# Plain fp32 instead of the three-product split for two K-tiles of layer 1, in every group of tiles 1 to 3

### What is the reference?

```python
e = jnp.stack([tbl_0[ids[:, 0]], ..., tbl_38[ids[:, 38]]], axis=1)   # 512 x 39 x 16

X0 = inputs
Xi = inputs
for W in weights:                       # W0: (39*39, 128), W1: (39*128, 128)
    mi = Xi.shape[1]
    z = jnp.einsum('bmd,bnd->bdmn', X0, Xi)
    z = z.reshape(z.shape[0], z.shape[1], M0 * mi)
    Xi = jnp.einsum('bdp,po->bod', z, W)
    res.append(Xi)
...
z = jnp.sum(jnp.concatenate(res, axis=1), axis=-1)      # 512 x 256

h = jnp.concatenate([z, dense_ctx], axis=1)
h = jnp.maximum(h @ W_top1 + b_top1, 0.0)
h = jnp.maximum(h @ W_top2 + b_top2, 0.0)
y = h @ W_top3
```

### Which lines change?

In tiles 1 to 3 (`q >= GROUPS`) a step was plain in K-tiles 1 and 3 of the groups that `early(q)` names, which are the last groups of tiles 1 and 2. Now K-tiles 1 and 3 are plain in every group of tiles 1 to 3. Tile 0 is as before. What each engine does in a plain step, and the counts that its semaphores wait for, follow from `plain(n)`.

```diff
@@ -96,7 +96,7 @@
     q, k = step(n)
     if k == KT - 1:
         return False
-    return n % PLAIN_EVERY == PLAIN_EVERY - 1 if q < GROUPS else early(q) and k in PLAIN_EARLY
+    return n % PLAIN_EVERY == PLAIN_EVERY - 1 if q < GROUPS else k in PLAIN_EARLY
```

### Where does the old version spend its time?

The page is one execution under the profiler, slowest core; times in us unless marked ns, Lnnn a source line. Parts: engine busy times, 40 slices in busy tenths (PEclk is TensorE's granted clock), DMA queues, the critical chain, the costliest instruction groups (busy, mean ns, idle before and its releaser), DMA issues. The chain is left out here.

```text
span 308.0 us, 3796 instructions
## 1 busy us (share of the span) xinstructions
PE 228.8 (74%) x1240; PEld 167.5 (54%) x1240; DVE 196.0 (64%) x306; ACT 171.3 (56%) x281; POOL 153.3 (50%) x160
## 2 busy tenths in 40 slices
PE   0710000259997975999983999999499999999697
PEld 0300000225553633988862666886377788887496
DVE  2250000569998735699969799987969796876200
ACT  1210000488887797366678478668656766466503
POOL 5777777777777787777777777730000000000000
PEclk9999999999999899799998699999989999999999
DMA  5980000000000000000000000000000000000000
GB/s 124 409 308 7 7 7 6 5 6 6 11 7 6 6 6 8 7 10 6 7 6 9 6 7 9 6 4 2 0 0 2 2 0 2 0 0 2 0 2 0
DMA packets 7866, 7.88 MB, mean 26 GB/s; under 512 B 4061, under 2 KB 6685, under 8 KB 7720
## 3 DMA queue, kind: packets, MB, share of 16 engines
q1 hardware_dynamic: 2856, 6.36, 5.7%
q0 software_dynamic: 4992, 1.29, 3.9%
HBM read 7.64 MB, written 0.00 MB: 25 GB/s over the span
## 5 line engine op out<-in xcount | busy, mean ns | idle before, releaser
L342 POOL DMA_INDIRECT emb<-in_tbl,ids x156 | 153.1, 982 | 49.9 <-issue 47.2
L550 DVE TENSOR_TENSOR pairs<-bank,left 128x512 f32<-128x512 f32 (+1 forms) x112 | 76.6, 685 | 22.6 <-PE bank L705 16.9
L381 ACT CAST pairs_hi<-pairs 128x512 fp32r<-128x512 f32 (+1 forms) x104 | 65.0, 625 | 19.0 <-DVE pairs L550 17.3
L563 DVE TENSOR_TENSOR pairs_lo<-pairs,pairs_hi 128x512 fp32r<-128x512 f32 x88 | 60.1, 683 | 2.3 <-ACT pairs_hi L381 1.9
L395 ACT COPY z_sb<-bank 128x320 f32<-128x320 f32 x64 | 44.6, 724 | 21.7 <-PE bank L758 21.3
L768 PEld LDWEIGHTS bank<-z_sb,w 128*128 128x128 f32 x312 | 43.4, 200 | 6.6 <-ACT z_sb L395 2.0
L758 PE MATMUL bank<-diag,x_sb 128*128 128x320 f32 x128 | 44.1, 439 | 2.9 <-ACT z_sb L395 2.9
L768 PE MATMUL bank<-z_sb,w 128*128 128x128 f32 x312 | 44.9, 286 | 0.8 <-ACT z_sb L395 0.8
L726 PE MATMUL bank<-pairs_hi,w_lo 128*128 128x512 f32 x68 | 40.5, 596 | 0.0
L705 PE MATMUL bank<-parts_t,sel 117*128 117x512 bf16 x96 | 35.5, 393 | 3.7 <-DVE parts_t L536 3.4
L682 PE MATMUL bank<-ident,parts 128*117 128x128 bf16 x64 | 5.3, 247 | 43.3 <-DVE parts L530 43.0
(11 more groups left out here) (73 smaller groups left out, 264.9 us busy)
## 6 DMA issues: line engine op xcount, KB each, us to landing
emb<-in_tbl,ids POOLq DMA_INDIRECT x156, 2.3
w<-in_w SPq DMA_DIRECT2D x1, 2496.0 KB, 12.8
wt<-in_wt SPq DMA_DIRECT2D x2, 512.0 KB, 13.5
w0f<-in_w0f SPq DMA_DIRECT2D x1, 448.0 KB, 4.6
w0f_mirror<-in_w0f_mirror SPq DMA_DIRECT2D x1, 448.0 KB, 5.3
w<-in_w SPq DMA_DIRECT2D x1, 448.0 KB, 6.0
w_mirror<-in_w_mirror SPq DMA_DIRECT2D x1, 448.0 KB, 6.8
sel_first<-in_sel_first SPq DMA_DIRECT2D x1, 409.5 KB
```

What stands on the lines that cost most here:

```text
L342: nc.gpsimd.indirect_dma_start(out=emb[:, t, f * D:(f + 1) * D], out_offset=None, in_=A[f"tbl_{f}"], in_offset=bass.IndirectOffsetOnAxis(a ...
L381: nc.scalar.copy(pairs_hi[n % PRING][0:r, :], pairs[n % PRING][0:r, :]).then_inc(s_pairs_hi, 1)
L550: nc.vector.tensor_tensor(pairs[n % PRING][0:r, :], sel_bank("right", n)[0:r, :], left[l % 2][0:r, :], ALU.mult).then_inc(s_pairs, 1)
L563: nc.vector.tensor_tensor(to[n % PRING][r0:r, :], pairs[n % PRING][r0:r, :], pairs_hi[n % PRING][r0:r, :].bitcast(F32), ALU.subtract).then ...
```

### What were the times without the change?

| | |
|---|---|
| median of 3 runs | 310.43 us (309.55 to 311.15) |
| the profiled execution | 309.8 us, span 308.0 us |
| mean granted TensorE clock | 0.972 of full speed |
| TensorE matmul busy | 228.8 us (74%), 1240 instructions |
| TensorE weight load busy | 167.5 us (54%), 1240 instructions |
| VectorE busy | 196.0 us (64%), 306 instructions |
| ScalarE busy | 171.3 us (56%), 281 instructions |
| GpSimd busy | 153.3 us (50%), 160 instructions |

### Did it help?

New time over old: 1.0149, so slower.

| | before | after |
|---|---|---|
| median | 310.47 us (309.55 to 311.15, 4 runs) | 315.10 us (313.62 to 316.27, 4 runs) |
| profiled execution, span | 309.8 us, 308.0 us | 316.27 us, 314.5 us |
| mean granted TensorE clock | 0.972 | 0.962 |
| TensorE matmul busy | 228.8 us | 233.9 us |
| VectorE busy | 196.0 us | 186.2 us |

The kernel became slower: the ratio is 1.0149, with a 95% interval of 1.0094 to 1.0203. The forecast was +1.9 us (its own sum, +2.0 us, would have given 312.4 and not 312.3 us); the medians differ by 4.6 us, and the profiled spans by 6.5 us.

The account below looks back on a forecast made before the run. The prediction took TensorE to set the pace in most changed groups and summed +2.9 us for dearer products, -0.4 for the first group of tile 2 and -0.5 for shorter waits to +2.0; it gave 312.3 us, range 310.7 to 313.6.

Parts of the forecast that it names:

- The price of a plain step: On TensorE, three split products (0.70 us) give way to one fp32 product (0.86 us): +0.16 us a step.
- TensorE sets the pace in most groups: Eighteen of the twenty new plain steps lie where TensorE sets the pace: 18 x 0.16 = +2.9 us.
- The first group of tile 2: At 177 to 189 us VectorE is nearly full and loses 1.37 us of work; credited 0.4 us net.
- The sum for the groups: All terms over the changed groups of tiles 1 to 3: +2.9 - 0.4 - 0.5 = +2.0 us.
- shorter waits elsewhere: Shorter waits for hi and lo parts, and ScalarE sooner at copies TensorE waits for: 0.5 us gained.
- No term for the end of the kernel: The forecast sum has no entry for the stretch behind the last changed group.

### Why was the prediction wrong?

The prediction said +1.9 us on the median, 312.3 us in a range of 310.7 to 313.6; measured were 315.1 us, +4.6 us. The main cause of the miss is TensorE's clock in the last 22 us of the kernel, behind all that the change touches. With the idle time there filled by unread matmuls the changed kernel took 312.5 us, and the old kernel with the same filling 310.4 us: 2.1 us are the change in the groups, and the other 2.6 us of the changed kernel (315.1 - 312.5) are the clock. By the intervals of the measured ratios each of the two shares is good to one or two us.

**The price of a plain step, +0.16 us on TensorE: right.** One fp32 product held the chain for 0.86 us after as before, three split ones for 0.70, and each of the four groups of tile 3 grew by 0.31 or 0.32 us for its two plain steps. The Trainium skill, page "FP8 and Floating Point Precision", section "TensorE Precision Notes", says that a true fp32 product is four passes through the array. The trace agrees: 0.86 us for 512 columns against 0.23 us for one fp32r product of the same size is a factor of 3.7. (The "two passes" of the prediction are the two records in which the trace shows such a product.)

**TensorE sets the pace in most groups: right.** Much of the work taken off, 12.9 us of ScalarE and 13.3 us of VectorE, turned into idle time: one wait of each for TensorE (ScalarE's for the interactions, VectorE's for the selections) grew by 8.9 and 8.8 us between 112 and 295 us.

**The first group of tile 2 is the exception and gives 0.4 us: right, a little more.** VectorE was busy 11.42 of 12 us around it. That group went from 9.80 to 9.20 us, in spite of its two dearer products. With the casts and subtractions made all the same, beside the plain products, it took 9.84 us, so it is their absence that shortened it.

**The sum for the groups, +2.0 us: right in size, in part by luck.** With the end filled in both kernels it is +2.1 us. But 0.5 us had been credited for shorter waits elsewhere, and that is hardly seen: with the end filled, six groups at the full clock (the second of tiles 1 and 2, and all of tile 3) grew by 1.77 us, of the 1.92 us that their twelve dearer products cost. In its place, 0.5 us of the difference of these two traces lies ahead of the first changed step. And where the clock was low for other lengths of time, one stretch was longer (5.17 us against 4.26 at the end of tile 0) and another shorter (9.95 against 10.94 in the last group of tile 1), which happens to cancel.

**No term for the end of the kernel: this is the step that failed.** The sum put nothing down for it, as if its 22.4 us were fixed; the row it could have been read from is the chain behind 285 us. There TensorE idles 1.26 us before the last transposes, and again in shorter pieces before layer 2. In the old kernel the clock stayed at 1.00 through all of it. In the changed kernel the same instructions came 2.5 us later, and about 1 us behind the same gap of 1.26 us the clock fell to 0.50 (1.2 GHz), for about 10 us: the small matmuls and interactions up to layer 2 took 7.1 us and not 4.8, layer 2 10.62 us and not 8.98, and the stretch 26.3 us. The other executions of the changed kernel were shorter (313.6 to 315.7 us in all); none of them was profiled.

That the fall hangs on when the idle time comes, and not on the plain steps, is shown by two variants of the changed kernel that differ only in how much work was added ahead of its last groups. With four more matmuls the end came 0.8 us later, the profiled execution had the same fall, and the median was 317.3 us; one of the four executions, of 313.3 us, seems by its time and mean clock to have kept more of the clock. With nine more matmuls the end came 2 us later, the clock stayed at 1.00, and the kernel took 314.6 us, no more than the changed kernel without them. The old kernel with eleven more matmuls fits this: it took 312 us in six executions and about 317 us in three, though no long one was profiled. What about the moment decides is not shown.

The Trainium skill, page "TensorE: Matmul & The Clock Gate", section "What's actually happening", says that the activity is judged in a free-running window that doesn't start with the kernel. By that rule, the same gap costs or doesn't cost by where it falls, and the two kinds of execution of one and the same kernel agree with it. The table of the same page of the Trainium skill, in its section "Why this matters for your kernels", warns of idle gaps longer than this one. By it this end would have kept its clock, as it did in the old kernel, and the changed kernel would have taken about 312.5 us; the fall came behind 1.26 us of idle time with light work after it, and the measurement decides.

**A second, smaller thing in the profiled execution.** It lost more than the other traces of the changed kernel at 202 to 217 us, before the embeddings of tile 3 are transposed: 15.05 us from the `turn_e` matmuls (L749) to those transposes, against 13.99 in the old kernel and 14.33 in the changed kernel with nine more matmuls. There ScalarE waited for the gather of tile 3 (start us, length us, what):

```profile
212.03 1.26 ACT L354 CAST parts<-emb 128x624 bf16<-128x624 f32 x1 [0.52 <-DMA emb<-in_tbl,ids]
```

In the kernel before the gathers ended at 203.4 us and this cast, at 210.64 us, waited for nothing. After, they ended at 210.6 us. That adds to the difference of the two profiles, not to the 2.1 us of the filled kernels: in the changed one of these the gathers ended at 208.3 us, and no such wait is listed.

### What carries over to other kernels?

A sum over the changed part is only half of a forecast: look also at every place behind it where TensorE idles for a microsecond and is followed by much work, and ask whether the clock would hold if that place came a little earlier or later. Half the price here, 2.6 of 4.6 us, was paid there, and five unread matmuls of 0.22 us in the gap and four behind it took it back. When a variant's executions fall into two groups some microseconds apart, compare the granted clock of each before explaining the median. The same goes for two traces cut into groups: compare only groups with the same clock.

Moving work off engines that wait onto the one that doesn't is priced by the busiest engine. Here 26 us of work were removed from two engines, and twenty dearer products at 0.16 us added 3.2 us; the groups became 2.1 us slower, so about 1 us came back. Most of what can be placed lies in the one group where VectorE was nearly full (9.84 us with the removed work put back, 9.20 without); in the four groups of tile 3 it was 0.06 us.

### What did the runs show of the hardware?

The clock of TensorE was halved about 1 us behind an idle time of only 1.26 us, in the traces of the changed kernel and of the same with four more matmuls. The same gap with the same instructions around it left the clock at 1.00 in the old kernel and in the changed kernel with nine more matmuls. The half clock cost 3.9 us in a stretch of 22.4 us.

Where it falls can also differ in parts of the program that no edit touched: over 167 to 175 us the mean was 0.57 in the old kernel, and 0.79 in the same kernel with matmuls added only in tile 3, behind 230 us.

The gathers of GpSimd were slower in the changed kernel, though nothing of theirs changed: 1027 ns each and not 982, over 156 of them. It isn't one execution: the three variants of the changed kernel without the splits had 1011 or 1012 ns, the kernel before and its two variants 973 to 982, and with the splits made after all 989. Why a less busy VectorE goes with slower gathers wasn't tried. The page's rows, before and then after:

```profile
L342 POOL DMA_INDIRECT emb<-in_tbl,ids x156 | 153.1, 982 | 49.9 <-issue 47.2
```

```profile
L342 POOL DMA_INDIRECT emb<-in_tbl,ids x156 | 160.2, 1027 | 49.9 <-issue 47.2
```
